# Self attention: the softmax shift reaches the stacked queries through VectorE copies and one-hot key rows instead of DMA

**Trace summary.** One profiled execution on the slowest core, in us unless ns is written; L12 is line 12 of the kernel. 1 busy time (PEld: TensorE's weight loads), 2 busy tenths in 40 slices (PEclk: granted clock), 3 DMA queues, 4 the chain that ended last, 5 costly groups with the idle time before them and its releaser, 6 DMA issues.

```text
span 380.7 us, 4950 instructions; the slowest of 8 cores (369.1 to 380.7 us)
## 1 busy us (share of the span) xinstructions
PE 294.5 (77%) x1663; PEld 176.4 (46%) x1668; DVE 254.8 (67%) x423; ACT 182.7 (48%) x345; POOL 199.5 (52%) x193
## 2 busy tenths in 40 slices
PE   0147994784587897686698799998997988998991
PEld 0125783662355575355353434443342333876650
DVE  1399540433695979398897499779994121795985
ACT  1445430343653636564101589788774688334110
POOL 8456531632396575898500257768812242374572
PEclk9999999596878969589556599999997899999997
DMA  7970889759836537479501462464777720000002
GB/s 162 283 234 1 200 190 218 184 153 254 234 118 222 108 110 172 87 210 197 144 2 65 157 201 93 146 205 154 176 180 216 212 70 2 0 2 0 30 0 83
DMA packets 38120, 52.09 MB, mean 137 GB/s; under 512 B 6945, under 2 KB 20449, under 8 KB 37805
## 3 DMA queue, kind: packets, MB, share of 16 engines
q1 hardware_dynamic: 33263, 42.96, 41.7%
q10 hardware_dynamic: 4832, 8.82, 9.9%
HBM read 31.48 MB, written 7.55 MB: 103 GB/s over the span
## 4 chain that ended last, share of the span: by engine, by line
PE 39%; DVE 22%; DMA 14%; SPq 7%; ACT 6%; issue 6%; POOL 5%; ACTq 1%; POOLq 0%; DVEq 0%
PE bank L1240 7%; PE bank L1197 7%; PE bank L1230 6%; DMA sa_kst<-sa_part_kl 5%; PE bank L1667 5%; PE bank L95 3%; PE bank L97 3%; PE bank L96 3%; DMA sa_lora_raw_a<-lora_a 2%; DMA sa_qst<-sa_mrow 2%; SPq L317 2%; DVE fw_mag L1482 2%; DVE xa_mneg L1299 2%; SPq L948 2%; DMA xa_craw<-c 2%
## 5 line engine op out<-in xcount | busy, mean ns | idle before, releaser
L1299 DVE TENSOR_REDUCE xa_mneg<-bank 128x1 f32<-128x512 f32 x128 | 80.1, 679 | 6.8 <-PE bank L1240 6.6
L1089 ACT ACTIVATE xa_prob<-bank 128x512 f32<-128x512 f32 x128 | 68.4, 602 | 25.9 <-PE bank L1230 25.0
L1469 POOL TENSOR_TENSOR fw_raw<-fw_raw,fw_mag 128x512 f32<-128x512 f32 x40 | 48.0, 1200 | 35.9 <-DVE fw_mag L1482 35.9
L1240 PE MATMUL bank<-xa_kst,xa_qst 63*128 63x512 f32 x128 | 51.7, 513 | 6.0 <-DVE xa_mneg L1299 3.1
L1230 PE MATMUL bank<-xa_qst,xa_kst 64*128 64x512 f32 x128 | 45.6, 505 | 3.6 <-DMA xa_qst<-xa_mrow 2.2
L1230 PEld LDWEIGHTS bank<-xa_qst,xa_kst 64*128 64x128 f32 x128 | 18.7, 197 | 37.4 <-ACT xa_prob L1089 24.3
L1197 PE MATMUL bank<-xa_prob,xa_v 128*32 128x512 f32 x256 | 35.8, 633 | 0.0
L606 DVE TENSOR_REDUCE sa_mneg<-bank 128x2 f32<-128x512 f32 x32 | 21.7, 682 | 20.5 <-PE bank L545 20.4
L1240 PEld LDWEIGHTS bank<-xa_kst,xa_qst 63*128 63x128 f32 x128 | 23.6, 215 | 24.0 <-DVE xa_mneg L1299 17.3
L415 ACT ACTIVATE sa_prob<-bank 128x512 f32<-128x512 f32 x32 | 18.9, 595 | 32.2 <-PE bank L534 29.1
L1603 POOL TENSOR_TENSOR ff_total<-ff_prod,ff_mag 128x512 f32<-128x512 bf16 x16 | 23.4, 1462 | 19.8 <-DVE ff_mag L1696 19.8
(11 more groups left out here) (190 smaller groups left out, 614.3 us busy)
## 6 DMA issues: line engine op xcount, KB each, us to landing
fw_raw<-wg ACTq DMA_DIRECT2D x32, 256.0 KB, 5.3
wg_rounded<-fw_mag SPq DMA_DIRECT2D x32, 128.0 KB, 3.9
ff_wg<-wg_rounded SPq DMA_DIRECT2D x32, 128.0 KB, 3.5
xa_kst<-xa_part_k SPq DMA_DIRECT2D x24, 128.0 KB, 3.8
xa_qst<-xa_part_q SPq DMA_DIRECT2D x24, 128.0 KB, 2.8
sa_qst<-sa_part_qh SPq DMA_DIRECT2D x8, 256.0 KB, 5.5
sa_kst<-sa_part_kh SPq DMA_DIRECT2D x8, 256.0 KB, 6.6
fw_raw<-wo SPq DMA_DIRECT2D x8, 256.0 KB, 3.4
```

The source lines that it names most:

```text
L1089: act.activation(prob[place[e]][:, :], banks[eb[e]][:, :], ACT.Exp, scale=X_SCALE)\
L1240: pe.matmul(banks[mb[m]][:, :], qst[u % 3][rows_of, n // 8, t * P:(t + 1) * P], kst[u % 3][rows_of, n // 8, :], start=True, stop=True).the ...
L1299: dve.tensor_reduce(mneg[:, n // XTURN, column:column + 1], banks[mb[m]][:, :], AX.X, ALU.max, negate=True).then_inc(s_mfree, 1)
L1469: pool.tensor_tensor(raw[:, :], raw[:, :], fmag[i % MADE][:, :], ALU.add).then_inc(s_fs, 1)
```

**Timings so far.**

- time, median of 3 runs: 384.67 us (383.31 to 386.47)
- profiled execution: 382.48 us; span of its slowest core 380.7 us
- busy over the span: TensorE 294.5, VectorE 254.8, GpSimd 199.5, ScalarE 182.7 us
- chain that ended last, by engine: PE 39%, DVE 22%, DMA 14%, SPq 7%, ACT 6%
- L534 matmuls (second scores): busy; idle before: 16.2 us; 17.7 us, of which 16.8 until a DMA to `sa_qst` from `sa_mrow`
- L606 maxima on VectorE: busy; idle before: 21.7 us; 20.5 us, nearly all until the L545 matmuls

**Reference program.**

```python
q = _split(lora_linear(x, Wq, bq, Bq, Aq))      # (B, 16, 256, 32)
k = _split(lora_linear(x, Wk, bk, Bk, Ak))
v = _split(lora_linear(x, Wv, bv, Bv, Av))
scores = jnp.einsum('bhqd,bhkd->bhqk', q, k) * SCALE
attn = jax.nn.softmax(scores, axis=-1)          # exp(score - row maximum), over its sum
out = jnp.einsum('bhqk,bhkd->bhqd', attn, v)
...
x = _layernorm(x + lora_linear(out, Wo, bo, Bo, Ao))
```

**Change tried.** The turned maxima are no longer moved by DMA. `qst` and `kst` get four shift rows (96 to 99) in place of one. In `kst`, row 96 + j is one for head j of the group and zero for the other three (a GpSimd copy of rows of the identity into `kst[0]`, and three DMAs to the others). TensorE turns the maxima with two transposes to four rows of 256, one per head. VectorE copies these four rows from the bank straight into `qst`, for head 0 first (`s_row`) and then, repeated, for the other three heads (`s_turned`); the one-hot key rows pick the row of the right head. `mrow`, its copy and the 16 DMAs with their issues on ScalarE go away, as do three memsets of one row at the start. In its slot the turn now stands ahead of the maxima of the next item. The exponentials start six slots after the maxima in both batches, so all that follows an item of the second batch moves up by two slots.

```diff
--- before.py
+++ after.py
@@ -99,7 +99,8 @@
 
 
 
-SELF_MAX_AT, SELF_EXP_AFTER, SELF_BIAS_AT = 7, (6, 8), 5
+SELF_MAX_AT, SELF_EXP_AFTER, SELF_BIAS_AT = 7, (6, 6), 5
+SELF_CONSTANTS = 6
 SELF_OUT_AFTER = 7
 SELF_PART_AFTER = 2, 3, 4
 
@@ -144,7 +145,6 @@
     bv = r.sb("sa_bv", [P, DC], F32)
     ones = r.sb("sa_ones", [P, SDH], F32)
     mneg = r.sb("sa_mneg", [P, 2, SG * CC], F32)
-    mrow = r.sb("sa_mrow", [SG * CC, 2, P], F32R)
     stats = r.sb("sa_stats", [P, 4, 6], F32)
     mv = r.sb("sa_mv", [P, 4, 2], F32)
     rstd = r.sb("sa_rstd", [P, 3, 4], F32)
@@ -195,12 +195,14 @@
     bank_of = [n % 3 for n in range(len(jobs))]
     chunks = [(n, u, c) for n, u in jobs for c in range(DC)]
     CHUNKS = 3
-    STACKED = (96, 96, 96, 112)
+    STACKED = (96, 112, 112, 112)
+    ROWS = slice(3 * SDH, 3 * SDH + SG)
     OUT_BANKS = (0, 1)
 
-    m_order = [(MAX_AT[i] + n, 0, (i, n)) for i in range(ITEMS) for n in range(SG)]
-    m_order += [(TURN_AT[i], 1, (i, "turn")) for i in range(ITEMS)]
-    m_at = {job: n for n, (_, _, job) in enumerate(sorted(m_order, key=lambda m: m[:2]))}
+    m_order = [(MAX_AT[i] + n, 1, (i, n)) for i in range(ITEMS) for n in range(SG)]
+    m_order += [(TURN_AT[i], 0, (i, "turn")) for i in range(ITEMS)]
+    m_jobs = [job for _, _, job in sorted(m_order, key=lambda m: m[:2])]
+    m_at = {job: n for n, job in enumerate(m_jobs)}
     SLOTS = range(NORM_AT[-1] + 4)
 
 
@@ -220,7 +222,7 @@
     s_ph, s_pl = s.sem("ph"), s.sem("pl")
     s_st = [s.sem(f"stack{u}") for u in range(SG)]
     s_mb, s_mfree = s.sem("mb"), s.sem("mfree")
-    s_row = [s.sem(f"row{n}") for n in range(2)]
+    s_row, s_turned = s.sem("row"), s.sem("turned")
     s_e, s_exp, s_av, s_od = s.sem("e"), s.sem("exp"), s.sem("av"), s.sem("od")
     s_den, s_out = s.sem("den"), s.sem("out")
     s_norm, s_oh, s_ol = s.sem("norm"), s.sem("oh"), s.sem("ol")
@@ -239,6 +241,14 @@
             wait.wait_ge(s_copied, u + 1)
         else:
             wait.wait_ge(s_pl, 2 * u + "qk".index(name) + 1)
+
+    def mb_left(wait, m):
+
+        i, n = m_jobs[m]
+        if n == "turn":
+            wait.wait_ge(s_turned, i + 1)
+        else:
+            wait.wait_ge(s_mfree, SG * i + n + 1)
 
     def tiles_of(b):
         return slice(CC * b, CC * (b + 1))
@@ -317,19 +327,21 @@
                 sp.dma_start(dst[u][r:3 * SDH:3].bitcast(F32),
                              part[name + parts[r]][:, :].bitcast(F32)).then_inc(s_st[u], 16)
 
-        wait.wait_ge(s_cst, 8)
+        wait.wait_ge(s_cst, SELF_CONSTANTS)
         for half in range(2):
             sp.dma_start(sums_dram[half], inv[1:9, :]).then_inc(s_zero, 16)
         zero_rows = inv[1:XPAD, :].rearrange("p (o n) -> p o n", o=1).broadcast_to([XPAD - 1, SG, COLS])
         sp.dma_start(pad_dram[0:XPAD - 1], zero_rows).then_inc(s_zero, 16)
-        sp.dma_start(pad_dram[XPAD - 1:XPAD], kst[1][96:97].bitcast(F32)).then_inc(s_zero, 16)
+        sp.dma_start(pad_dram[XPAD - 1].rearrange("j (s n) -> (j s) n", n=SDH), ones[0:SG * COLS // SDH, :])\
+          .then_inc(s_zero, 16)
+        for u in (1, 2):
+            sp.dma_start(kst[u][ROWS].bitcast(F32), kst[0][ROWS].bitcast(F32)).then_inc(s_st[u], 16)
 
         for slot in SLOTS:
             yield
             if slot == 2:
-                wait.wait_ge(s_zero, 64)
                 wait.wait_ge(s_xl, DC)
-                sp.dma_start(kst[3][96:97].bitcast(F32), pad_dram[XPAD - 1:XPAD]).then_inc(s_st[3], 16)
+                sp.dma_start(kst[3][ROWS].bitcast(F32), kst[0][ROWS].bitcast(F32)).then_inc(s_st[3], 16)
             for name in "qk":
                 for u, _ in now(slot, STACK_AT[name]):
                     stack(name, u)
@@ -345,11 +357,12 @@
         pool.affine_select(out=ident[:, :], in_=ident[:, :], compare_op=ALU.not_equal,
                            fill=1.0, base=0, pattern=[[-1, P]], channel_multiplier=1)\
             .then_inc(s_cst, 1)
-        for n, (tile, value) in enumerate([(ones[:, :], 1.0), (mhalf[:, :], -0.5), (inv[:, :], 0.0),
-                                           *((k[96:97].bitcast(F32), 1.0) for k in kst[:3])]):
+        for n, (tile, value) in enumerate([(ones[:, :], 1.0), (mhalf[:, :], -0.5), (inv[:, :], 0.0)]):
             wait.wait_ge(s_cst, n + 2)
             pool.memset(tile, value).then_inc(s_cst, 1)
-        wait.wait_ge(s_cst, 8)
+        wait.wait_ge(s_cst, SELF_CONSTANTS - 1)
+        pool.tensor_copy(kst[0][ROWS], ident[ROWS, 3 * SDH:3 * SDH + SG].broadcast_to([SG, SG, COLS])).then_inc(s_cst, 1)
+        wait.wait_ge(s_cst, SELF_CONSTANTS)
         for n in MERGE:
             low_lora(pool, wait, "a", n)
         wait.wait_ge(s_llo["a"], len(MERGE))
@@ -413,12 +426,6 @@
                 wait.wait_ge(s_e, e + 1)
                 wait.wait_ge(s_av, (e - PROBS) // SG + 1)
                 act.activation(prob[:, e % PROBS, :, :], eb[e % 2][:, :], ACT.Exp, scale=S_SCALE).then_inc(s_exp, 1)
-            for i, _ in now(slot - 1, TURN_AT):
-                b, u = divmod(i, SG)
-                wait.wait_ge(s_mfree, m_at[i, "turn"] + 1)
-                for t in range(CC):
-                    act.dma_start(qst[u][96:97, :, b * L + t * P:b * L + (t + 1) * P].bitcast(F32),
-                                  mrow[SG * t:SG * (t + 1), i % 2, :].bitcast(F32)).then_inc(s_row[i % 2], 16)
             for u, _ in now(slot, PART_AT["v"]):
                 wait.wait_ge(s_pj, at["v", u] + 1)
                 act.activation(v[:, u, :], pj[bank_of[at["v", u]]][:, :], ACT.Copy).then_inc(s_copied, 1)
@@ -427,7 +434,7 @@
                     n = at[name, u]
                     wait.wait_ge(s_pj, n + 1)
                     if u:
-                        wait.wait_ge(s_st[u - 1], 96)
+                        wait.wait_ge(s_st[u - 1], STACKED[u - 1])
                     act.activation(part[name + "h"][:, :], pj[bank_of[n]][:, :], ACT.Identity,
                                    bias=bqk[:, m, u:u + 1]).then_inc(s_ph, 1)
             if slot == LAST_WEIGHT_AT:
@@ -528,29 +535,36 @@
             for i, n in now(slot, EXP_AT, SG):
                 b, u = divmod(i, SG)
                 e = SG * i + n
-                wait.wait_ge(s_row[i % 2], 32 * (i // 2 + 1))
+                wait.wait_ge(s_row, i + 1)
+                if n:
+                    wait.wait_ge(s_turned, i + 1)
                 wait.wait_ge(s_exp, e - 1)
                 for t in range(CC):
                     last = pe.matmul(eb[e % 2][:, t * L:(t + 1) * L],
-                                     kst[u][0:97, n, b * L + t * P:b * L + (t + 1) * P],
-                                     qst[u][0:97, n, b * L:(b + 1) * L], start=True, stop=True)
+                                     kst[u][0:ROWS.stop, n, b * L + t * P:b * L + (t + 1) * P],
+                                     qst[u][0:ROWS.stop, n, b * L:(b + 1) * L], start=True, stop=True)
                 last.then_inc(s_e, 1)
+            for i, _ in now(slot, TURN_AT):
+                m = m_at[i, "turn"]
+                wait.wait_ge(s_cst, SELF_CONSTANTS)
+                mb_left(wait, m - 2)
+                mb_left(wait, m_at[i, SG - 1])
+                for t in range(CC):
+                    last = pe.transpose(mb[m % 2][0:SG, t * P:(t + 1) * P], mneg[:, i % 2, SG * t:SG * (t + 1)],
+                                        ident[:, :])
+                last.then_inc(s_mb, 1)
             for i, n in now(slot, MAX_AT, SG):
                 b, u = divmod(i, SG)
                 m = m_at[i, n]
                 wait.wait_ge(s_st[u], STACKED[u])
-                wait.wait_ge(s_mfree, m - 1)
+                if m >= 2:
+                    mb_left(wait, m - 2)
                 wait.wait_ge(s_merged, DC * len(MERGE))
                 for t in range(CC):
                     last = pe.matmul(mb[m % 2][:, t * L:(t + 1) * L],
                                      qst[u][0:96, n, b * L + t * P:b * L + (t + 1) * P],
                                      kst[u][0:96, n, b * L:(b + 1) * L], start=True, stop=True)
                 last.then_inc(s_mb, 1)
-            for i, _ in now(slot, TURN_AT):
-                m = m_at[i, "turn"]
-                wait.wait_ge(s_cst, 8)
-                wait.wait_ge(s_mfree, max(m - 1, m_at[i, SG - 1] + 1))
-                pe.transpose(mb[m % 2][0:SG * CC, 0:P], mneg[:, i % 2, :], ident[:, :]).then_inc(s_mb, 1)
             for name, u, c in chunks[CHUNKS * slot:CHUNKS * (slot + 1)]:
                 project_chunk(name, u, c)
             for i, _ in now(slot, OUT_AT):
@@ -600,16 +614,19 @@
                 wait.wait_ge(s_bvh, 1)
                 dve.tensor_tensor(bvl[:, :, :], bv[:, :].broadcast_to([P, DC, P]), bvh[:, :, :].bitcast(F32),
                                   ALU.subtract).then_inc(s_bob, 1)
+            for i, _ in now(slot, TURN_AT):
+                m = m_at[i, "turn"]
+                wait.wait_ge(s_mb, m + 1)
+                b, u = divmod(i, SG)
+                row = mb[m % 2][0:SG, 0:L].rearrange("p (o n) -> p o n", o=1)
```

(11 more changed lines are left out.)

**Estimate beforehand.** No single engine was taken to bound the kernel between 68 and 190 us; a chain hops between engines in fixed order. 384.67 - 10.0 (DMA) + 4 (copies) = 378.7, called 378.5 us, range 371 to 386 us.

**Outcome.** Run time went up by 1.2%.

The changed kernel took 385.59 us (median of 20 runs, 382.69 to 389.44) beside 383.53 us for the kernel before. The ratio of the two is 1.0124, with a 95% interval of 1.0097 to 1.0151. The change made the kernel 1.2% slower, and its profiled execution took 384.46 us.

What follows compares the result with a forecast made beforehand.

Steps and rivals of the forecast that it cites:

- Removing the DMA takes 10.0 us off the chain: Self attention, 68 to 190 us: the DMAs of turned maxima (5.46, 3.37 us) and 1.18 us of issue leave the chain.
- The copies cost 8.6 us of VectorE: VectorE's two copies per item (0.40 and 0.94 us) add 1.07 us over the old copy, 8.6 us for eight items.
- About half of it is on the path: VectorE, 77% busy from 100 to 165 us, cannot fit all copies into gaps; about 4 us lands on the path.
- The turn's earlier place costs TensorE little: Turning the maxima ahead of the next item's maxima in its slot should cost TensorE little; no time was added.
- The shorter lag lets the tail start as early as the data allow, rather than giving time by itself: Second batch's lag: self attention's tail and cross attention start as early as data allow; no time was counted for it.
- The named way to be slower: VectorE's order paces the items, removing the DMA gains nothing, 8.6 us of copies delay maxima: about 390 us; slower by over 1%: 0.15.

**Why the prediction was wrong.**

The prediction was 378.5 us, 1.6% faster; measured was a kernel 1.24% slower (ratio 1.0124, 1.0097 to 1.0151). It took 10.0 us off for the DMA, added 4 us for the copies, and put the two changes of order that come with them at nothing. Those two terms are where it failed.

**The main cause.** The two changes of order that came with the copies cost more than the copies gain. Against the kernel before, the copies with the old order take 0.9898 of the time (0.9834 to 0.9963); with the turn moved ahead of the maxima 0.9983 (0.9935 to 1.0030); with the shorter lag instead 1.0030 (0.9987 to 1.0073); with both, the changed kernel, 1.0124. So the lag of six slots for the second batch costs 1.3 to 1.4% (1.0030 / 0.9898 and 1.0124 / 0.9983), the turn's earlier place 0.9% (0.9983 / 0.9898 and 1.0124 / 1.0030), and the copies in place of the DMA gain 1.0%. For the lag the intervals of each pair lie apart. For the turn they lie apart with the short lag and overlap a little with the long one.

**Removing the DMA takes 10.0 us off the chain.** The steps on the chain were there, but most of the gain went to the next wait. The first exponential of item 1 comes 7.9 us earlier (83.2 against 91.1 us, mean of the cores). Then the engines run up against cross attention's loads. ScalarE idled for 8.8 us ahead of them, first for a weight and then for the input `c`, in place of 1.9 us, and `c` came only 2.4 us earlier (97.3 against 99.8). With the copies in the old order the first maximum of item 4 was 2.5 us ahead, and the kernel gained 1.0% (0.4 to 1.7%), about 3.9 us, where 10.0 off and 4 on make 6.0. Time taken off this chain counted only up to the next transfer that hardly moved with it.

**The copies cost 8.6 us of VectorE.** Right in size: 417 and 941 ns against 269 ns make 8.7 us. **About half of it is on the path.** That depends on the order. In the old order the copies in place of the DMA came out 1.0% ahead. In the changed order, leaving out the second copy (7.5 us in all; heads 1 to 3 then lack their shift) takes the kernel from 1.0124 to 0.9896 (0.9781 to 1.0010) of the time before. Between the first maximum of item 4 and the last maximum that saved 2.5 us of TensorE's waiting; 2.9 us more came from the same matmuls at a higher granted clock (0.93 in place of 0.85), and whether the copy has a part in that stays open.

**The turn's earlier place costs TensorE little.** This step failed, by 0.9%. The turned maxima lie in one of the two banks that the first scores alternate between. Behind the maxima of its slot, the turn's copies have the time to the next slot. Ahead of them, the first scores of the same or the next slot need that bank at once: on the slowest core they waited 5.7 us for the second copy from 100 to 150 us, against 0.4 us with the turn last and the same lag. Most of that took the place of other waits (10.2 against 8.1 us in all). The cost came once: from the last maximum of item 3 to that of item 4 it took 11.3 us, and 8.7 with the turn last (11.1 and 8.9 with the lag of eight), and nothing more was lost up to the last maximum. At like clocks the order cost 1.1 to 1.3 us there. The rest went with TensorE's granted clock, 0.72 against 0.93 as the mean of the cores; that the wait brought the clock down was not tried.

**The shorter lag lets the tail start as early as the data allow, rather than giving time by itself.** This step failed most, by 1.3 to 1.4%. Each engine executes its list in order, so two slots less of lag do not only start the tail earlier; they put scores, exponentials and sums of other items ahead of the remaining maxima. With the turn last in both, the stretch from the first maximum of item 4 to the last maximum grew from 35.6 to 39.4 us, and TensorE's busy time in it from 30.3 to 34.2 us (218 matmuls a core, then 254), with 5.1 to 5.3 us idle in both. Of these 3.8 us, 2.6 came back up to the last reciprocal. Then the tail of item 7 grew from 6.7 to 9.9 us, because it met other tiles of the weight rounding between its steps: GpSimd was busy for 9.7 of the 9.9 us, and VectorE for 7.7 us in place of 5.0. Moving the last rounding tiles up by the same two slots brought the changed kernel from 1.0124 to 1.0048 (1.0012 to 1.0084). So a part of the lag's cost, in the trace 1.2 of about 4 us, is shown to be this misfit. Why the rest of the longer stretch of maxima is not given back later was not tried by itself; that the residual add waits for the order and not for its data is seen in the trace.

**The named way to be slower** was VectorE's copies delaying the maxima. With the copies in the old order the last maximum came 1.2 us earlier than before (143.1 against 144.3 us), in the changed kernel 4.9 us later (149.2); the prediction did not price the order.

**What to carry to other kernels.**

Where every engine runs a fixed list, moving a step up by some slots is a change of its own: it delays what it now stands ahead of, and it changes what falls between the later steps. Price it apart from the cheaper operation that it comes with, and time the cheaper operation in the old order first. Before removing a wait, look for the next transfer that does not move with it, and look at who needs the bank that a new copy holds. Compare the granted clock and the count of matmuls of two stretches before the longer one is put down to waiting.

**What the runs showed of the hardware.**

A copy by VectorE of four partitions out of a bank cost by its elements per partition, not by its size: 417 ns for 4x256 and 941 ns for 4x768, 1.02 ns for each further element, while the residual add over 128 partitions of 512 took 655 ns. The four rows of one item, 4 KB, took 0.42 us for the first head where the DMA of before stood on the chain for 5.46 and 3.37 us, in two of the eight items; the copies took VectorE's time, though, and the DMA's did not.

The same instructions took microseconds more at a lower granted clock of TensorE. In the kernel before, the 215 matmuls and what stands between them from the first maximum of item 4 to the last maximum took 32.2 and 33.3 us on two cores at full clock, and 36.8 us on a core at 0.86 of it; TensorE was busy for 26.4 and 26.6 us of it, and for 30.2 us.
